# A two-layer windowed-attention block: turning q, k and x tiles by transposing DMAs in place of identity matmuls

## The diff under test

The identity matmuls of q, k and x in the steps and VectorE's copies after them go. The sync engine issues `dma_start_transpose` instead, SBUF to SBUF, 128x512 bf16 each: one per q or k tile, two per x tile. `qn` has four buffers instead of two, `xnb` two instead of one. `yh` gets 16 columns of room per window instead of 1, and the scratch of dynamic DMAs is set to 8192. The q/k/v units rotate over four PSUM banks instead of three. The last two products that write `qn` come one slot earlier. In the first step the turns stand in slot order, in the second after the w1 work of the same slot, and from the third on three slots behind. The first window's x tiles are still turned by matmuls ahead of the steps.

```diff
-MUL_AT = {6: 0, 7: 1, 8: 2, 9: 3, 14: 4, 15: 5, 17: 6, 18: 7}
-TR_AT = {8: 0, 9: 1, 10: 2, 11: 3, 16: 4, 17: 5, 19: 6, 20: 7}
+MUL_AT = {6: 0, 7: 1, 8: 2, 9: 3, 14: 4, 15: 5, 16: 6, 17: 7}
-P1H_AT = {8: 0, 9: 1, 11: 2, 12: 3, 16: 4, 17: 5, 19: 6, 20: 7}
-TR_SLOT = {i: k for k, i in TR_AT.items()}
...
-    nc = bass.Bass("TRN2", target_bir_lowering=False)
+    nc = bass.Bass("TRN2", target_bir_lowering=False, dynamic_dma_scratch_size=8192)
...
-    yh = at("yh", [128, 4, NW, WIN + 1], BF16, 32768)
-    o = 65600
+    yh = at("yh", [128, 4, NW, WROW], BF16, 32768)
...
-    qn = [at(f"qn{i}", [128, 512], BF16, R1 + 4096 + 1024 * i) for i in range(2)]
-    xnb = at("xnb", [128, D], BF16, R1 + 18432)
+    xnb = [at("xnb0", [128, D], BF16, R1 + 18432), at("xnb1", [128, D], BF16, R1 + 4096)]
+    qn = [at(f"qn{i}", [128, 512], BF16, o + 65280 + 1024 * i) for i in range(4)]
...
+    def sp_tq(sp, n, i):
+        dst = qT if i < 4 else kT[n % 2]
+        t0 = (i % 4) * 128
+        if i == 0 and n:
+            sp.wait_ge(pe_s, CB[n])
+        sp.wait_ge(v_qn, n * 8 + i + 1)
+        sp.dma_start_transpose(out=dst[:, :, t0:t0 + 128], in_=qn[i % 4][:]
+                               ).then_inc(d_tq[i % 4], 16)
+
+    def sp_tx(sp, m, j):
+        X = (m - 1) * 4 + j
+        t0 = j * 128
+        sp.wait_ge(q1_xn, X + 1)
+        sp.dma_start_transpose(out=yl[:, :, m * WIN + t0:m * WIN + t0 + 128],
+                               in_=xnb[X % 2][:, 0:512]).then_inc(d_tx[X % 2], 16)
+        sp.dma_start_transpose(out=yh[:, :, m, HD + t0:HD + t0 + 128],
+                               in_=xnb[X % 2][:, 512:1024]).then_inc(d_tx[X % 2], 16)
+
+    def sp_turns(sp, n, k):
+        if n < NSTEP and k in MUL_AT:
+            sp_tq(sp, n, MUL_AT[k])
+        if n + 1 < NW and k in P1XN_AT:
+            sp_tx(sp, n + 1, P1XN_AT[k])
+
     def sp_spill(sp, m):
         if m == 0:
             sp.wait_ge(p1_ev, 4)
         else:
-            sp.wait_ge(q1_ev, 8 * m)
+            for i in range(2):
+                sp.wait_ge(d_tx[i], 64 * m)
...
+                    for k in range(PAIRS):
+                        sp_turns(sp, n, k)
                 if s >= 0:
                     for k in range(0 if s == 0 else 4, 10):
                         sp_w1s(sp, s, k)
+                        sp_turns(sp, n, k if s == 0 else k - 3)
                     sp_W(sp, n, 2)
                     for k in range(10, 12):
                         sp_w1s(sp, s, k)
+                        sp_turns(sp, n, k if s == 0 else k - 3)
...
                     sp_w1s(sp, s, k)
+                    sp_turns(sp, n, k if s == 0 else k - 3)
...
+                if j < 2 and n + 1 < NW:
+                    pl.wait_ge(d_tx[j], 64 * (n + 1))
...
-            if ga == 1 and s + 2 < NW and k in P1H_AT:
-                pe_p1(pe, s + 2, k)
...
         if u == 0:
             pe.wait_ge(a_h2, n * 8)
-        elif u >= 3:
-            q = u - 3
+            if 1 <= n < NW:
+                for i in range(2):
+                    pe.wait_ge(d_tx[i], 64 * n)
+        elif u >= 4:
+            q = u - 4
             if q < 8:
                 pe.wait_ge(a_cp, n * 8 + q + 1)
         for kc in range(NKC):
-            mm = pe.matmul(out=PS[:, 4 + u % 3, :], lhsT=hv(kc, w, tt * 128, 128),
+            mm = pe.matmul(out=PS[:, 4 + u % 4, :], lhsT=hv(kc, w, tt * 128, 128),
                            rhs=src[:, kc, :], start=(kc == 0), stop=(kc == NKC - 1))
         mm.then_inc(pe_a, 1)
-
-    def pe_p1(pe, m, k):
-        h = P1H_AT[k]
-        X = (m - 1) * 4 + h // 2
-        pe.wait_ge(q1_xn, X + 1)
-        if h:
-            pe.wait_ge(q1_ev, (m - 1) * 8 + h)
-        nt = len([q for q in TR_AT if q < k])
-        if nt:
-            pe.wait_ge(v_tr, (m - 1) * 8 + nt)
-        for q in range(4):
-            kc = (h % 2) * 4 + q
-            mm = pe.matmul(out=PS[:, 7, q * 128:(q + 1) * 128],
-                           lhsT=xnb[:, kc * 128:(kc + 1) * 128], rhs=ident[:],
-                           start=True, stop=True)
-        mm.then_inc(q1_tr, 1)
-
-    def pe_tr(pe, n, i):
-        I = n * 8 + i
-        if n + 1 < NW:
-            pe.wait_ge(q1_ev, n * 8 + len([q for q in P1H_AT if q <= TR_SLOT[i]]))
-        pe.wait_ge(v_qn, I + 1)
-        if i:
-            pe.wait_ge(v_tr, I)
-        for p in range(4):
-            mm = pe.matmul(out=PS[:, 7, p * 128:(p + 1) * 128],
-                           lhsT=qn[i % 2][:, p * 128:(p + 1) * 128], rhs=ident[:],
-                           start=True, stop=True)
-        mm.then_inc(pe_t, 1)
...
         if j == 0:
-            pe.wait_ge(v_tr, n * 8 + 8)
+            for i in range(4):
+                pe.wait_ge(d_tq[i], 32 * (n + 1))
             pe.wait_ge(a_v, n * 4 + 4)
...
-                elif k in P1H_AT:
-                    pe_p1(pe, 1, k)
-                if n < NSTEP:
-                    if k in UNIT_AT:
-                        pe_unit(pe, n, UNIT_AT[k])
-                    if k in TR_AT:
-                        pe_tr(pe, n, TR_AT[k])
+                if n < NSTEP and k in UNIT_AT:
+                    pe_unit(pe, n, UNIT_AT[k])
...
-        S = PS[:, 4 + u % 3, :]
+        S = PS[:, 4 + u % 4, :]
...
-        if X:
-            act.wait_ge(q1_tr, 2 * X)
-        act.activation(out=xnb[:], in_=xr[X % 2][:], func=AF.Identity,
+        if X >= 2:
+            act.wait_ge(d_tx[X % 2], 32 * (X // 2))
+        act.activation(out=xnb[X % 2][:], in_=xr[X % 2][:], func=AF.Identity,
...
-        else:
-            act.wait_ge(pe_t, n * 8 + 8)
+        elif n + 1 < NW:
+            for i in range(2):
+                act.wait_ge(d_tx[i], 64 * (n + 1))
...
-    def dve_p1h(dve, m, k):
-        h = P1H_AT[k]
-        t0 = (h // 2) * 128
-        dst = (yl[:, :, m * WIN + t0:m * WIN + t0 + 128] if h % 2 == 0
-               else yh[:, :, m, 1 + t0:1 + t0 + 128])
-        dve.wait_ge(q1_tr, (m - 1) * 8 + h + 1)
-        dve.tensor_copy(out=dst, in_=PS[:, 7, :].rearrange("p (g t) -> p g t", t=128)
-                        ).then_inc(q1_ev, 1)
-
     def dve_slot(dve, s, n, k):
-        if n + 1 < NW and k in P1H_AT:
-            dve_p1h(dve, n + 1, k)
...
-            if I >= 2:
-                dve.wait_ge(pe_t, I - 1)
-            dve.tensor_tensor(out=qn[i % 2][:].rearrange("p (h d) -> p h d", d=DH),
+            if I >= 4:
+                dve.wait_ge(d_tq[i % 4], 16 * (I // 4))
+            dve.tensor_tensor(out=qn[i % 4][:].rearrange("p (h d) -> p h d", d=DH),
                               in0=qa[i % 4][:].rearrange("p (h d) -> p h d", d=DH),
                               in1=ss[:, b, i % 4, :].unsqueeze(2).to_broadcast([128, 8, DH]),
                               op=ALU.mult).then_inc(v_qn, 1)
-        if k in TR_AT:
-            i = TR_AT[k]
-            I = n * 8 + i
-            dst = qT if i < 4 else kT[n % 2]
-            dve.wait_ge(pe_t, I + 1)
-            if i == 0 and n:
-                dve.wait_ge(pe_s, CB[n])
-            dve.tensor_copy(out=dst[:, :, (i % 4) * 128:(i % 4) * 128 + 128],
-                            in_=PS[:, 7, :].rearrange("p (g t) -> p g t", t=128)
-                            ).then_inc(v_tr, 1)
...
         if p == 0:
-            dve.wait_ge(pe_t, n * 8 + 8)
+            dve.wait_ge(p_t2, n * 16 + 16)
...
                     else:
-                        dve.wait_ge(q1_ev, 8 * n)
+                        for i in range(2):
+                            dve.wait_ge(d_tx[i], 64 * n)
```

More of the change, by code:

```diff
@@ L26 @@
 BF = ml_dtypes.bfloat16
+HD = 16
+WROW = WIN + HD
 def _host_consts():
@@ L236, in build_program @@
     yl = at("yl", [128, 4, NT], BF16, 0)
-    yh = at("yh", [128, 4, NW, WIN + 1], BF16, 32768)
-    o = 65600
+    yh = at("yh", [128, 4, NW, WROW], BF16, 32768)
+    CO = 32768 + 8 * NW * WROW
+    o = CO
     ident = at("ident", [128, 128], BF16, o)
@@ L286, in build_program @@
     assert base + o + 64512 <= nc.sbuf_usable_end
-    xnb = at("xnb", [128, D], BF16, R1 + 18432)
+    xnb = [at("xnb0", [128, D], BF16, R1 + 18432), at("xnb1", [128, D], BF16, R1 + 4096)]
+    qn = [at(f"qn{i}", [128, 512], BF16, o + 65280 + 1024 * i) for i in range(4)]
+    assert base + o + 69376 <= nc.sbuf_usable_end
     junk2 = [at("junk2", [128, D], BF16, R1 + 16384), at("junk3", [128, D], BF16, R1 + 2048)]
@@ L304, in build_program @@
     v3 = [at(f"v3_{i}", [128, D], BF16, o + 12288 + 2048 * i) for i in range(8)]
-    sT3 = [at(f"sT3_{i}", [128, 384], BF16, o + 28672 + 768 * i if i < 5 else 65600 + 256)
+    sT3 = [at(f"sT3_{i}", [128, 384], BF16, o + 28672 + 768 * i if i < 5 else CO + 256)
            for i in range(6)]
@@ L312, in build_program @@
     g_sb = [at(f"g_sb{i}", [128, D], BF16, o + 61184 + 2048 * i) for i in range(2)]
-    ost = {nm: [at(f"o{nm}{i}", [128, 1], F32, 65600 + 1120 + 64 * i2 + 32 * i) for i in range(2)]
+    ost = {nm: [at(f"o{nm}{i}", [128, 1], F32, CO + 1120 + 64 * i2 + 32 * i) for i in range(2)]
            for i2, nm in enumerate(("s1", "s2", "mean", "m2", "var"))}
```

(33 more changed lines are left out.)

## The program it belongs to

```python
# per core: x is [4096, 1024] f32
xn = layernorm(x)
q, k, v = split(xn @ W_qkv + b_qkv)              # band attention, span 256, no softmax
s = layernorm_affine((q @ k.T / 512 * band) @ v)
y = xn
for l in range(2):                               # 8 heads of 64, window 512
    h = shift_token(y)                           # upper 512 features come from the token before
    q, k, v = split(h @ wqkv[l])
    q, k = rotary_xpos(l2norm(q) * qs[l], l2norm(k) * ks[l])
    y = y + local_attention(q, k, v) @ wo[l]     # own window and the one before
    h = layernorm_affine(shift_token(y))
    a, g = split(h @ w1[l] + b1[l])              # 2 x 2730
    y = y + (a * gelu(g)) @ w2[l] + b2[l]
out = x + s * silu(y)
```

## Baseline

| | |
|---|---|
| time, median of 3 | 3352.34 us (3349.9 to 3353.7) |
| span of the profiled execution, slowest core | 3488.9 us (cores: 3443.3 to 3488.9) |
| PE busy | 3246.3 us, 93% |
| VectorE / ScalarE / GpSimd busy | 44% / 44% / 17% |
| DMA | 463.57 MB, mean 133 GB/s |
| chain that ended last | PE 75%, DMA 7%, ACT 6%, DVE 6%, issue 5% |

### Profiler output for the unedited kernel

The page is one execution under the profiler, slowest core; times in us unless marked ns, Lnnn a source line. Parts: engine busy times, 40 slices in busy tenths (PEclk is TensorE's granted clock), DMA queues, the critical chain, the costliest instruction groups (busy, mean ns, idle before and its releaser), DMA issues.

```text
span 3488.9 us, 47804 instructions; the slowest of 8 cores (3443.3 to 3488.9 us)
## 1 busy us (share of the span) xinstructions
PE 3246.3 (93%) x15626; PEld 1424.8 (41%) x15626; DVE 1545.8 (44%) x2335; ACT 1525.9 (44%) x2163; POOL 592.4 (17%) x649
## 2 busy tenths in 40 slices
PE   3598999999989999999999999999999999999996
PEld 1243444444434343444344434343434344444443
DVE  4444445454535353534444343444343420345446
ACT  3444454545444535343535353535342411255355
POOL 4130304040404040303031212122121100000000
PEclk8699999999999999999999999999988888888886
DMA  6698656565666656443333334343423262122212
GB/s 134 125 207 208 173 162 164 163 164 163 159 155 168 155 157 154 133 142 116 135 114 128 117 129 140 110 145 104 144 92 104 96 211 99 48 73 83 87 61 91
DMA packets 116350, 463.57 MB, mean 133 GB/s; under 512 B 12464, under 2 KB 20784, under 8 KB 108592
## 3 DMA queue, kind: packets, MB, share of 16 engines
q1 hardware_dynamic: 99744, 392.94, 34.2%
q0 software_dynamic: 12336, 52.90, 10.4%
q10 hardware_dynamic: 4032, 14.68, 1.4%
HBM read 470.43 MB, written 72.35 MB: 156 GB/s over the span
## 4 chain that ended last, share of the span: by engine, by line
PE 75%; DMA 7%; ACT 6%; DVE 6%; issue 5%; POOL 1%; DVEq 0%; ACTq 0%; SPq 0%; POOLq 0%
PE ps L671 30%; PE ps L779 10%; PE ps L696 9%; PE ps L882 8%; PE ps L885 4%; PE ps L759 4%; PE ps L792 4%; DMA w1sl<-w1s 3%; PE ps L740 2%; DVE o_asm L1302 1%; ACT pT L1031 1%; PE ps L903 1%; DMA w2sl<-w 1%; DVE efd L1321 1%; PE ps L917 1%
## 5 line engine op out<-in xcount | busy, mean ns | idle before, releaser
L671 PE MATMUL ps<-h2n,w1sl 128*128 128x512 bf16 x5504 | 1280.0, 387 | 41.3 <-ACT h2n L1071 18.5
L671 PEld LDWEIGHTS ps<-h2n,w1sl 128*128 128x128 bf16 x5504 | 538.4, 99 | 685.2 <-issue 163.2
L779 PE MATMUL ps<-ffn,w2sl 128*128 128x512 bf16 x2816 | 693.2, 391 | 16.8 <-DMA w2sl<-w 14.2
L1227 DVE SCALAR_TENSOR_TENSOR ffn<-ps,c_cols,gel 128x512 bf16<-128x512 f32 x336 | 252.2, 751 | 713.3 <-PE ps L671 534.4
L1013 ACT ACTIVATE gel<-ps,c_cols 128x512 bf16<-128x512 f32 x336 | 230.7, 687 | 475.4 <-PE ps L671 474.2
L779 PEld LDWEIGHTS ps<-ffn,w2sl 128*128 128x128 bf16 x2816 | 266.6, 100 | 352.3 <-issue 128.9
L1031 ACT ACTIVATE pT<-ps,negm 128x1024 bf16<-128x1024 f32 (+3 forms) x312 | 326.0, 1078 | 98.6 <-PE ps L740 98.3
L646 POOL TENSOR_TENSOR efp<-yh,rs 128x512 f32<-128x512 bf16 x48 | 75.8, 1580 | 1468.0 <-DVE nb L1418 1468.0
L882 PE MATMUL ps<-xnT,W 128*128 128x512 bf16 x1024 | 279.3, 436 | 1.2 <-DVE yh L1310 1.2
L587 POOL TENSOR_TENSOR t<-qc,tab 128x512 f32<-128x512 bf16 x128 | 163.3, 1276 | 583.9 <-ACT qc L944 395.3
L1292 DVE TENSOR_TENSOR pT<-pT,c_mask_pf 128x512 bf16<-128x512 bf16 (+1 forms) x312 | 113.6, 364 | 254.7 <-ACT pT L1031 253.5
(11 more groups left out here) (137 smaller groups left out, 3105.4 us busy)
## 6 DMA issues: line engine op xcount, KB each, us to landing
w1sl<-w1s SPq DMA_DIRECT2D x330, 512.0 KB, 4.0
w2sl<-w2s SPq DMA_DIRECT2D x120, 704.0 KB, 4.5
W<-wqks SPq DMA_DIRECT2D x45, 1024.0 KB, 10.1
x<-x SPq DMA_DIRECT2D x32, 512.0 KB, 3.5
out<-x SPq DMA_DIRECT2D x32, 512.0 KB, 2.6
xr<-x ACTq DMA_DIRECT2D x28, 512.0 KB, 6.2
w1sl<-w POOLq DMA_DIRECT2D x22, 512.0 KB, 10.0
w1s<-w1sl SPq DMA_DIRECT2D x22, 512.0 KB, 10.5
```

The lines of the kernel that those rows point to most:

```text
L671: mm = pe.matmul(out=PS[:, 2 * (k % 2) + ga, :], lhsT=w1sl[K % 4][:, kc, ga * 128:(ga + 1) * 128], rhs=h2n[:, kc, :], start=(j == 0), stop ...
L779: mm = pe.matmul(out=PS[:, c % 2, :], lhsT=w2sl[C % 2][:, fk, :], rhs=ffn[:, fk, :], start=(fk == 0), stop=(fk == PAIRS - 1))
L1227: dve.scalar_tensor_tensor(out=ffn[:, k, :], in0=PS[:, 2 * (k % 2) + 1, :], scalar=b1_c(s // NW, 1, k), in1=gel[k % 2][:], op0=ALU.add, op ...
```

## On the chip

Change in run time: +1.7%.

The changed kernel takes 3412.26 us at the median (3398.79 to 3421.31) against 3352.34 us (3349.9 to 3353.7) for the kernel before; the ratio is 1.0167, 95% interval 1.0144 to 1.019, about 56 us.

The account below looks back on a forecast made before the run. The prediction took TensorE, 93% busy in both transformer layers, as the bound. It summed 3352 - 66 (gross gain) + 15 (added waits) to about 3301 us, range 3255 to 3390.

Parts of the forecast that it names:

- TensorE sets the time, so its freed time and waits count: Both transformer layers: TensorE is 93% busy, VectorE 44%, so TensorE time and TensorE waits are what counts.
- A gross gain of 66 us: q, k and x: removing 184 identity matmul groups saves about 41 us, their waits 25 us, about 66 us gross.
- Some waits lie in the first step, which GpSimd's rotation holds back anyway: First step: GpSimd's rotation holds back some of the 46 us of waits anyway, so 25 us were counted.
- 15 us for later w1 loads and the longer way to the first scores: Weight-cast stretch and first step: 15 us added for more load waits and for landings ahead of the first scores.
- The delay comes from the queue waiting for VectorE's product: Sync queue: each turn waits for VectorE's product before the next w1 load, delaying loads perhaps 3 us, mostly unseen.
- The strongest way to the other side: Sync queue: transposing DMAs hold engines longer, w1 comes late, 0.8 us per turn, 147 us, about 3433 us; slower 0.24.
- The fourth bank gives next to nothing: PSUM banks of the units: a fourth bank was claimed to give next to nothing, with no figure.

## Looking back

### Why the prediction was wrong

The forecast was 3301 us, faster; the kernel became 1.67% slower, about 56 us. A *turn* here is one transposing DMA of a 128x512 tile, and a step is one window in one layer, counted from 0. **The main cause is that the turns share the 16 DMA engines and the in-order weight queue with the GpSimd queue's loads, copies and casts of the first eight steps.** They come through slowly there, hold the queue at issue, and make the kT tiles and the w1 weights late for TensorE. Two numbers show it. Letting GpSimd's loads and copies of the first step wait for that step's turns, with nothing else changed, took the ratio to the kernel before from 1.0167 to 1.0039, and step 0 from 182.9 to 148.2 us (164.8 before the change). Holding the casts of steps 2 to 7 back until each step's turns had landed brought the parts of these steps up to their first score matmuls, in which all turns stand, from 667 to 604 us, against 633 before the change (the displaced casts then cost more than that behind the turns, and the whole took 1.0442 times as long as the kernel before). In step 1, which lost 17.6 us, no such separation was made.

- *TensorE sets the time, so its freed time and waits count: right.* Where no casts run, in the second layer, the steps fell by 14.0 us together, 0.22 us for each of 64 groups of four matmuls, exactly the distance read from the timeline before.
- *A gross gain of 66 us, 41 for the matmuls and 25 for waits on the one PSUM bank: about right, but only where nothing collides, and partly by luck.* Without the collisions step 0 gained 16.6 us, steps 2 to 7 29 us up to their first scores, the second layer 14.0 us, 60 us in all, step 1 not counted. The three come from different runs, so 60 us is an estimate, and step 0 gave more than it had been given in the forecast.
- *Some waits lie in the first step, which GpSimd's rotation holds back anyway: wrong.* Once its turns were undisturbed, the first scores came at 85.1 us in place of 101.3. The last of the eight products that are turned was written at 76.8 to 79.7 us after the change, against 92.0 to 95.0 before: taking the bank and VectorE's copies out of that chain did pay.
- *15 us for later w1 loads and the longer way to the first scores: this term failed, and it is the miss.* By the estimate of the gain it was about 56 + 60 = 116 us. It had been priced from the medians, a w1 load at 4.0 us and a store at 6.3 us, and from a slack of three pairs, over 10 us. Among the casts w1 loads already took up to 18.6 us before the change (step 6), and the DMA engines were 84% busy. So there was little slack to spend. Afterwards loads took up to 20.7 us in that step, and TensorE's waits for the streamed w1 weights rose from 13.6 to 61.4 us, with the granted clock at 1.2 GHz for some 7 us around each of the larger ones. The first step, counted in the same 15 us, alone lost 18.1 us: its kT tiles made TensorE wait 55.0 us.
- *The delay comes from the queue waiting for VectorE's product: wrong.* The kernel before with these waits of the sync queue put in, and no transfer, took 1.0009 times as long (0.9988 to 1.003). Issuing the turns later, to shorten those waits, raised TensorE's waits for w1 to 113.0 us on the slowest core, in the one execution that can be compared.
- *The strongest way to the other side, turning DMAs that hold the engines longer than plain ones so that w1 loads come late, 0.8 us per turn and 3433 us: near in the time, and right in part,* at an estimated 116 / 184 = 0.63 us per turn and 3412 us. The turns do hold the engines longer: eight took 5.0 us of the 16 engines' time in a step of the second layer, eight plain DMAs of the same bytes 3.0 us. With plain DMAs of the same size at the same places, which copy and don't turn, the ratio was 1.0042, and steps 1 to 7 took what they had taken before the change, so they still did not get the gain. What that account missed is that the price isn't one per turn: in the second layer nothing of the 0.22 us that each turn saved was lost, and those that met GpSimd's loads and copies in step 0 cost about 35 us.
- *The fourth bank gives next to nothing: right.* With three banks and q and k still turned by DMA, the second layer took 1326.4 us against 1327.9.

What stays open: how much of the loss in steps 1 to 7 is the small packets and how much the turning itself, as rows of 1 KB changed both at once; and whether x turns are dearer than others or sixteen turns a step more than twice as dear as eight. With x turned by matmuls and q and k by DMA, steps 2 to 7 took 1062.1 us, against 1059.6 before and 1082.3 after the change.

### What to carry to other kernels

Price a DMA that replaces matmuls by the stretch where it will run, not by the median landing: look at the DMA share and the longest landings of the window, and ask what else is queued there and in what packet size. Work moved to a shared in-order queue must not stand in front of the weights unless that stretch has room; here eight turns a step gained 1.75 us in the second layer, where the DMA engines had been 0.41 busy in the part that holds the turns, and brought no gain with the casts, where they had been 0.76 to 0.84 busy; sixteen a step lost time there. If a bulk transfer of another queue isn't urgent, let it wait for the small urgent ones, and mind what it then falls upon: one such wait won back 1.28 of the 1.67 points, another moved eight casts onto the next weights and cost 2.75 points more.

### What the runs showed of the hardware that was not expected

- A queue can be held in the issue of one DMA: 33.57 us for a transposing DMA of 128 KB while two of its kind were still out beside copies in packets of 32 KB, against 1.2 us when undisturbed.
- A transposing DMA of 128 KB between SBUF tiles lands in 2.4 us at best and a plain one in 2.0 us. The Trainium skill, "Advanced Engine Details and Errata", section "X-Bar Transpose (TRN2)", states that such DMAs are as fast as regular ones. Undisturbed, that comes close in the landing; in the engines' time it does not, with 5.0 us for eight against 3.0 us for eight plain ones. Among the casts it held still less: the 256-byte packets, 18 ns at the median in every step from the second on, had stragglers of up to 3735 ns in step 6 of the changed kernel, and the DMA engines' time in them rose from 5.0 us for 8 turns in the second layer to 18.4 us for 16 turns there.
- In steps 2 to 7 of the changed kernel's slowest core, each wait of TensorE of 4 to 8.4 us came with 6.8 to 10.2 us at a granted clock of 0.5 (1.2 GHz); all stretches at that clock made 68 us there, against 3.4 us before the change. Sixteen matmuls of 3.62 us then took 5.28 us after a wait of 8.36 us, and 6.57 us after one of 4.00 us.
